# Choosing each expert's rows: a change to the rank and tie stage of a fused tokens, attention and expert-choice kernel

## The chip, the cores and the metric

The kernel runs on 1 core of one Trainium2 chip. The metric is the device time of one execution in microseconds (us); lower is better.

## What is computed

128 images of 176x208 are cut into 143 patches each and projected to 128 numbers; a class token and 32 text tokens join them, which makes 176 tokens an image (22,528 in all). One attention layer follows, and then an expert layer in which each of 8 experts chooses its own 1,024 tokens. The part that matters here is that choice:

```
logits = x_flat @ Wr
probs = jax.nn.softmax(logits, axis=0)
vals, idx = jax.lax.top_k(probs.T, C)
selected = x_flat[idx]
h = jax.nn.gelu(jnp.einsum('ecd,edf->ecf', selected, W1) + b1[:, None, :], approximate=False)
out_e = jnp.einsum('ecf,efd->ecd', h, W2) + b2[:, None, :]
weighted = vals[..., None] * out_e
output = jnp.zeros_like(x_flat).at[idx.reshape(-1)].add(weighted.reshape(-1, Dd))
```

The softmax runs over all tokens, C is 1024, and top_k takes equal probabilities in token order.

## The kernel before, in words

It is one program with five instruction streams (TensorE or PE, VectorE or DVE, ScalarE or ACT, GpSimd or POOL, SyncE or SP) that wait for each other's semaphores. Each stream runs in the order in which its lines stand; nothing reorders them.

1. **Start.** SP's queue loads the patch weights, the pixels of image pairs 0 and 1, the small weights and then the late ones (L437 to L440: helper matrices, `rank_u` and the 2 MB each of W1 and W2). Pair 2's pixels (`load_x`, L400) are queued behind them, once pair 0's buffer is free.
2. **Main loop.** 64 steps, one for each pair of images, do the projection, the attention and the rows that go to DRAM (`out` and `xm_dram`). Behind it DVE makes constants in bfloat16 (L1108 to L1116) and takes the largest logit of each expert.
3. **Search.** 15 steps in which DVE, ACT and PE count how many probabilities reach three candidates and so find the 1024th largest of each expert. It ends with `limit`, one value for each expert (L1206).
4. **Choosing the rows** (L1211 to L1295 on DVE, L670 to L724 on PE). The probabilities `prb` lie as 88 partitions x 8 experts x 256 columns (`HALF` is 88, `COLS` is 256 = `BLK` 2 blocks of 128). Masks `eq` (equal to the limit) and `gt` (above it) are made for all 8 experts. For the ties, PE counts equals inside a column and over columns (`tie_ranks`), DVE scans the column counts (L1225), compares them with `need`, how many equals are wanted (L1231), and adds `gt` to that: `sel`. DVE then takes the difference of neighbouring columns (`dsel`). PE turns both and sums over rows: the chosen rows of each column, the table of prefix differences (`table`, L697), and the rank at which each column begins (`first`, L702). `columns_begun(e)` marks for each of the 1024 ranks which columns have begun, `lookup(e)` multiplies that by the table on PE, and `find_rows(e)` on DVE turns the looked-up prefixes into the 1024 row numbers of expert e. `LOOK = 4` experts are done so before the expert stage; a later one follows each expert.
5. **Experts.** POOL issues the transfers by row number: `gather(e)` is 8 issues (L1412), `add_rows(n)` 4 issues for half an expert (L1422). Its order is fixed: gathers of experts 0, 1, 2; then for each e the gather of e + 3 and the two halves of `add_rows` of e. PE turns gathered rows (`turn_gathered`, L738), makes the value logits (L746), multiplies by W1 (`expert_up`) and W2 (`expert_down`, L771); ACT keeps, applies GELU; DVE splits the inputs (`split_inputs`, L1302 to L1307) and adds the bias and the weight (`weigh`, L1322 and L1327), which makes `y` ready for `add_rows`.

```
for e in range(RING):
    gather(e)
for e in range(E):
    if e + RING < E:
        gather(e + RING)
    add_rows(2 * e)
    add_rows(2 * e + 1)
```

`gather(e)` waits for row numbers (`b_ro`), `add_rows(n)` for `y` (`c_y`), and the first half of expert e also for the landed rows of expert e - 1.

Of the kernel before, what the change touches and what calls it, by code (L numbers as in the profile page):

```python
# [21 lines left out]
HALF = TOK // 2  # L22
# [30 lines left out]
BIG = 1 << 16  # L53
RANKED = (0, 1, 3, 4, 5, 6, 7, 2)
LOOK = 4
# [4 lines left out]
def fusion_program(nc, x, txt, tok_w, tok_b, cls, pos, w_up, b_up, w_e2, w_e2t, b_e2, b_e2t, w_kq, b_kq,  # L60
                   wr, w1, b1, w2, b2, ident, upto, after, before, group, rank, number, out):
# [16 lines left out]
    with ctx:  # L78
# [9 lines left out]
        after_s = sb("after_s", [HALF, HALF])  # L88
        before_s = sb("before_s", [128, 128])
        group_s = sb("group_s", [128, 128])  # L90
# [3 lines left out]
        after_b = sb("after_b", [HALF, HALF], bf16)  # L94
        ones_b = sb("ones_b", [HALF, HALF], bf16)
# [103 lines left out]
        cntg = sb("cntg", [HALF, E])  # L199
        scan = shared[0:HALF, 0:E * COLS].rearrange("p (e c) -> p e c", e=E)  # L200
        gteq = shared[0:HALF, E * COLS:2 * E * COLS].bitcast(bf16).rearrange("p (w e c) -> p w e c", w=2, e=E)
        gt, eq = gteq[:, 0], gteq[:, 1]
        need = sb("need", [HALF, E])
        zero_s = sb("zero_s", [HALF, COLS])
        tie = sb("tie", [HALF, E, COLS], bf16)
        sel = sb("sel", [HALF, E, COLS + 1], bf16)
        dsel = sb("dsel", [HALF, E, COLS], bf16)
        table = sb("table", [128, E, BLK, TW], bf16)
        tot = sb("tot", [128, BLK, E])
# [107 lines left out]
        b_th = sem("threshold_steps")  # L317
        b_gt = sem("above_ready")
        b_ga = sem("above_counted")
        b_eq = sem("equal_ready")  # L320
        b_nd = sem("need_ready")
        b_rk = sem("tie_ranks_done")
        b_sc = sem("scan_steps")
        b_se = sem("sel_ready")
        b_tb = sem("table_done")
        b_ta = sem("table_kept")
        b_pf = sem("first_ranks_done")
        b_fr = sem("first_ranks_kept")
# [59 lines left out]

        def chunk(rows, c):


            return rows[:, STARTS[c]:STARTS[c] + 128]
# [6 lines left out]
        def _(sp):  # L399
# [96 lines left out]
        def _(pe):  # L496
# [178 lines left out]
            pe.wait_ge(b_eq, 1)  # L675
            for e in RANKED[:-1]:
                tie_ranks(e)
            pe.wait_ge(b_gt, 1)
            pe.matmul(B[2][0:HALF, 0:E], ones_s[0:HALF, 0:HALF], cntg[:], start=True,
                      stop=True).then_inc(b_ga, 1)  # L680
            pe.wait_ge(b_nd, 1)
            tie_ranks(RANKED[-1])


            pe.wait_ge(b_se, 1)
            for w in range(2):
                for e in range(E):
                    for b in range(BLK):
                        at = 16 * w + b * E + e
                        last = pe.matmul(B[4][:, at:at + 1], sel[:, e, 1 - w + b * 128:1 - w + (b + 1) * 128],  # L690
                                         ones_b[:, 0:1], start=True, stop=True)
            last.then_inc(b_tb, 1)
            pe.wait_ge(b_se, 2)
            for e in range(E):
# [811 lines left out]
```

## Time and profile before

| | |
|---|---|
| median of 3 runs | 1179.63 us (1179.48 to 1180.28) |
| the profiled execution, its own time | 1181.24 us |
| its span, first to last instruction | 1179.4 us |
| busy: PE, DVE, ACT, POOL | 988.7, 687.7, 678.5, 668.8 us |
| granted PE clock, mean of the span | 0.905 |
| DMA | 99.11 MB, mean 84 GB/s |

Starts are in us from the span's start. The main loop lasts until about 858 us, the search until 933, choosing the first expert's rows until 957; from 958.56 on POOL issues transfers. Busy shares are means over these very different stages, so the stage from 930 on is read by itself. A clock of 1.00 is 2.4 GHz, 0.50 is 1.2 GHz.

### The profile page before, as it was taken

The page shows a single profiled execution, that of the slowest core. Times are in us where ns is not written, and L with a number is a line of the kernel's source. Part 1 is how long each engine was busy: PE and PEld are TensorE (multiplying, and loading weights), DVE is VectorE, ACT ScalarE, POOL GpSimd, SP SyncE. Part 2 cuts the span into 40 slices and gives each one's busy share as a digit, 9 for nine tenths or more (in the row PEclk, how much of TensorE's full clock was granted, in tenths as well). Part 3 has the DMA queues.
Part 4 walks back from the last instruction along what each step waited for, and adds up shares of the span by engine and source line. Part 5 has one row for each costly group of instructions (what it writes and reads, how often), then busy time and mean ns, then how long its engine had stood idle before and what let it go on. Part 6 is the DMA issues. An engine that isn't in the chain of part 4 may idle for free.

```text
span 1179.4 us, 24875 instructions
## 1 busy us (share of the span) xinstructions
PE 988.7 (84%) x6959; PEld 873.9 (74%) x6959; DVE 687.7 (58%) x2305; ACT 678.5 (58%) x1529; POOL 668.8 (57%) x772
## 2 busy tenths in 40 slices
PE   3799999999999999999999999999736639967760
PEld 3688888888888888888888888888624438866650
DVE  1466666666666666666666666666558874522210
ACT  1476776776776776776776776775436305533310
POOL 2565665665665665665665665664100037888875
PEclk9799999999999999999999999999755558988885
DMA  9223323323323323323323323322120001333232
GB/s 341 78 89 111 104 87 107 108 88 105 109 87 107 106 88 107 107 88 105 109 89 102 112 88 106 108 89 55 47 43 0 0 23 50 42 41 39 40 30 27
DMA packets 99249, 99.11 MB, mean 84 GB/s; under 512 B 34322, under 2 KB 89106, under 8 KB 98962
## 3 DMA queue, kind: packets, MB, share of 16 engines
q1 hardware_dynamic: 87954, 90.33, 24.9%
q0 software_dynamic: 11264, 8.40, 5.1%
q8 instruction: 16, 0.26, 0.1%
q14 instruction: 15, 0.12, 0.0%
HBM read 70.69 MB, written 27.98 MB: 84 GB/s over the span
## 4 chain that ended last, share of the span: by engine, by line
PE 63%; POOL 13%; DVE 9%; issue 8%; DMA 3%; SPq 1%; ACT 1%; ACTq 0%; DVEq 0%; POOLq 0%
PE bank L382 12%; PE bank L383 9%; PE bank L384 9%; POOL out L1422 8%; PE bank L563 7%; POOL xs L1412 5%; PE bank L573 4%; PE bank L606 4%; PE bank L528 4%; DVE st L1019 3%; PE bank L607 3%; PE bank L611 2%; PE bank L580 2%; PE bank L609 2%; DVE rest_T L1061 2%
## 5 line engine op out<-in xcount | busy, mean ns | idle before, releaser
L1352 POOL TENSOR_TENSOR parts<-xs,parts 128x858 fp32r<-128x858 f32 x128 | 260.5, 2036 | 306.3 <-ACT parts L800 306.3
L817 ACT ACTIVATE shared<-bank,bup_s 128x352 f32<-128x352 f32 x256 | 134.3, 550 | 105.9 <-PE bank L384 105.9
L382 PE MATMUL bank<-parts 128*128 128x286 f32 (+1 forms) x448 | 148.6, 332 | 25.3 <-POOL parts L1352 14.5
L384 PE MATMUL bank<-parts 128*128 128x286 f32 (+1 forms) x448 | 140.4, 313 | 0.0
L383 PE MATMUL bank<-parts 128*128 128x286 f32 (+1 forms) x448 | 139.8, 312 | 0.0
L1412 POOL DMA_INDIRECT xs<-xm_dram,row x64 | 64.0, 999 | 119.9 <-DVE row L1285 100.7
L800 ACT CAST parts<-xs 128x858 fp32r<-128x858 f32 x128 | 115.3, 902 | 12.8 <-DMA xs<-in_x 12.8
L1422 POOL DMA_INDIRECT out<-lg_y,row x64 | 104.3, 1630 | 26.0 <-issue 18.3
L1364 POOL TENSOR_TENSOR rs<-rs,half_s 128x3 f32<-128x3 f32 x128 | 109.4, 855 | 10.0
L382 PEld LDWEIGHTS bank<-parts 128*128 128x128 f32 x448 | 86.3, 193 | 32.0 <-issue 20.4
L1072 DVE SCALAR_TENSOR_TENSOR h<-bank,rinv,shared 128x136 f32<-128x136 f32 x192 | 57.2, 353 | 87.0 <-PE bank L611 87.0
L563 PE MATMUL bank<-we_s,shared 128*128 128x136 f32 x768 | 99.4, 279 | 0.0
L563 PEld LDWEIGHTS bank<-we_s,shared 128*128 128x128 f32 x768 | 96.5, 190 | 0.0
L382 PE MATMUL bank<-xnT_hi,wup_lo 128*128 128x352 f32 x256 | 90.2, 352 | 1.1 <-DVE xnT_lo L992 1.1
L384 PEld LDWEIGHTS bank<-parts 128*128 128x128 f32 x448 | 86.0, 192 | 2.9
L383 PEld LDWEIGHTS bank<-parts 128*128 128x128 f32 x448 | 86.3, 193 | 2.1
L1019 DVE BATCH_NORM_STATS2 st<-bank 128x6 f32<-128x128 f32 x192 | 44.4, 287 | 72.6 <-PE bank L528 72.6
L836 ACT ACTIVATE xm<-h,shift,rs 128x128 f32<-128x128 f32 x192 | 80.8, 483 | 7.8 <-POOL shift L1371 7.8
L383 PE MATMUL bank<-xnT_hi,wup_hi 128*128 128x352 f32 x256 | 84.0, 328 | 0.0
L384 PE MATMUL bank<-xnT_lo,wup_hi 128*128 128x352 f32 x256 | 83.7, 327 | 0.0
L848 ACT ACTIVATE shared<-bank,nmax 128x176 f32<-128x176 f32 x192 | 75.9, 404 | 12.8 <-DVE nmax L1011 7.4
L606 PE MATMUL bank<-emb,side_T 112*128 112x136 f32 x256 | 56.6, 303 | 29.8 <-DVE rest_T L1061 29.6
(206 smaller groups left out, 2425.0 us busy)
## 6 DMA issues: line engine op xcount, KB each, us to landing
xs<-in_x SPq DMA_DIRECT2D x64, 858.0 KB, 4.6
w_s<-in_w SPq DMA_DIRECT2D x2, 2048.0 KB
out<-h SPq DMA_DIRECT2D x64, 56.0 KB
xm_dram<-xm SPq DMA_DIRECT2D x64, 56.0 KB
out<-h SPq DMA_DIRECT2D x64, 55.5 KB
xm_dram<-xm SPq DMA_DIRECT2D x64, 55.5 KB
shared<-in_txt SPq DMA_DIRECT2D x64, 32.0 KB, 4.2
out<-h SPq DMA_DIRECT2D x64, 32.0 KB
```

Of the source, the lines that this page charges most:

```text
L382: pe.matmul(to, w_lo, x_hi, start=start, stop=False)
L383: pe.matmul(to, w_hi, x_hi, start=False, stop=False)
L384: return pe.matmul(to, w_hi, x_lo, start=False, stop=stop)
L563: last = pe.matmul(B[7][:, c * XD:(c + 1) * XD], chunk(hid[:, 2 + m, :], c), we2_s[:, m, :], start=(m == 0), stop=(m == 1))
L606: pe.matmul(to, side_T[:, m, :], emb[0:SIDE, m, :], start=True, stop=False)
L800: act.copy(xs_hi[:, part, :], xs[:, par, part, :]).then_inc(s_xh, 1)
L817: act.activation(hid[:, m, 0:2 * TOK], UP[m][:, 0:2 * TOK], ACT.Relu, bias=bup_s[:, m:m + 1]).then_inc(s_ra, 1)
L836: last = act.activation(xm[:, par, c, :], h1[:, par, c, 0:D], ACT.Identity, bias=shift[:, 1, c:c + 1], scale=rs2[:, 1, c:c + 1])
L1352: pool.tensor_tensor(xs_lo[:, part, :], xs[:, par, part, :], xs_hi[:, part, :].bitcast(f32), ALU.subtract).then_inc(s_xl, 1)
L1364: pool.tensor_tensor(rs[:, 1, :], rs[:, 0, :], half_s[:, 0:3], ALU.pow).then_inc(s_r[1], 1)
L1412: pool.indirect_dma_start(out=g[:, e % RING, c, :], out_offset=None, in_=xm_dram, in_offset=bass.IndirectOffsetOnAxis(ap=row[:, e, c:c + 1 ...
L1422: pool.indirect_dma_start(out=rows_dram, in_=y[:, n % 4, c, :], in_offset=None, out_offset=bass.IndirectOffsetOnAxis(ap=row[:, e, 4 * q + ...
```

## The change

The tie stage goes. Masks are made for four experts at a time (`compare`), without counting. PE turns each mask and takes prefixes over the 88 rows of a column in one matmul (`prefixes`), ACT keeps the column totals (`keep_totals`), and five small matmuls in bfloat16 give the equals and the rows above before each column and the number above in all (`ranks_before_columns`). DVE turns these into `first` and into how many equals each column may use (`first_ranks`), and from the prefixes into those of the chosen rows (`choose`). PE takes the difference of neighbouring columns with shift matrices (`prefix_changes`), and ACT instead of DVE keeps the table (`keep_table`). The rows of expert 0 are found as soon as the first four experts are through; masks and ranks of experts 4 to 7 come behind them. `LOOK` is 5. A 128x4x128 load, `shifts`, takes the place of the 88x88 `after`.

```diff
-LOOK = 4
+LOOK = 5
+HE = E // 2
...
-            for dst, src in ((upto_s, upto), (after_s, after), (before_s, before), (group_s, group),
+            for dst, src in ((upto_s, upto), (before_s, before), (shifts_s, shifts), (group_s, group),
...
-            def tie_ranks(e):
-                pe.matmul(B[e][0:HALF, 0:COLS], after_b[:], eq[:, e, :], start=True, stop=True)
-                pe.matmul(B[e][0:HALF, COLS:2 * COLS], ones_b[:], eq[:, e, :], start=True,
-                          stop=True).then_inc(b_rk, 1)
...
+            def prefixes(g):
+
+                if g:
+                    pe.wait_ge(b_ch, 2)
+                for w, ready in enumerate((b_eq, b_gt)):
+                    for e in range(g * HE, (g + 1) * HE):
+                        pe.wait_ge(ready, e + 1)
+                        for b in range(BLK):
+                            at = (e % 2 * BLK + b) * HALF
+                            last = pe.matmul(B[2 * w + e % HE // 2][:, at:at + HALF],
+                                             gteq[:, w, e, b * 128:(b + 1) * 128], upto_b[:], start=True, stop=True)
+                        if e % 2:
+                            last.then_inc(b_px, 1)
...
+            def ranks_before_columns(g):
+
+                pe.wait_ge(b_to, 4 * g + 4)
...
+            def prefix_changes(k):
+
+                pe.wait_ge(b_ch, k + 1)
+                if k >= 2:
+                    pe.wait_ge(b_ta, k - 1)
+                of, to = chosen[:, k % 2], table_bank(k)
+                pe.matmul(to[:, :, 0, 0:HALF], change_b, of[:, :, 0, :], start=True, stop=True)
+                pe.matmul(to[:, :, 1, 0:HALF], change_b, of[:, :, 1, :], start=True, stop=False)
+                pe.matmul(to[:, :, 1, 0:HALF], wrap_b, of[:, :, 0, :], start=False, stop=True)
...
+            def keep_totals(g):
+
+                for n in range(4):
+                    act.wait_ge(b_px, 4 * g + n + 1)
+                    act.copy(totals[:, g, n // 2, n % 2 * 2:n % 2 * 2 + 2, :],
...
+            def keep_table(k):
+
+                act.wait_ge(b_df, k + 1)
+                act.copy(table[:, 2 * k:2 * k + 2, :, 0:HALF + 1], table_bank(k)).then_inc(b_ta, 1)
...
+            def compare(g):
+
+                for to, op, ready in ((eq, ALU.is_equal, b_eq), (gt, ALU.is_gt, b_gt)):
+                    for e in range(g * HE, (g + 1) * HE):
+                        dve.tensor_scalar(to[:, e, :], prb[:, e, :], limit[:, e:e + 1], None, op).then_inc(ready, 1)
...
+            def choose(k):
+
+
+                if k >= 2:
+                    dve.wait_ge(b_df, k - 1)
...
+                dve.scalar_tensor_tensor(out=nties[:, m], in0=equal, scalar=-1.0,
+                                         in1=most.unsqueeze(2).to_broadcast([128, 2 * BLK, HALF]),
+                                         op0=ALU.mult, op1=ALU.max).then_inc(b_nt, 1)
+                dve.wait_ge(b_nt, k + 1)
+                dve.tensor_tensor(chosen[:, m].rearrange("p e b n -> p (e b) n"), above, nties[:, m],
+                                  ALU.subtract).then_inc(b_ch, 1)
```

**DVE, from the limits to the first rows.** Of the program before; `shared` holds the masks and the scans, `bank` is what PE left in PSUM:

```order
L1212 TENSOR_SCALAR shared<-prb,limit 88x256 x8
L1215 TENSOR_SCALAR shared,cntg<-prb,limit 88x256 x8
L1225 SCALAR_TENSOR_TENSOR shared<-zero_s,bank 88x256 x7
L1222 TENSOR_SCALAR need<-bank 88x8
L1225 SCALAR_TENSOR_TENSOR shared<-zero_s,bank 88x256
L1231 SCALAR_TENSOR_TENSOR tie<-shared,need,bank 88x256 x8
L1236 TENSOR_TENSOR sel<-tie,shared 88x8x256
L1238 TENSOR_TENSOR dsel<-sel 88x2048
...
L1248 CAST table<-bank 128x4x88
L1254 COPY first<-bank 128x16
L1262 TENSOR_SCALAR begun<-rank_u,first 128x1024 x4
L1272 TENSOR_TENSOR slot<-number_s,bank 128x4 x2
```

Of the program after, the same place on DVE up to the second group's masks:

```order
L1255 TENSOR_SCALAR shared<-prb,limit 88x256 x8
L1264 TENSOR_SCALAR nneed<-bank 128x4
L1267 SCALAR_TENSOR_TENSOR nequal<-bank,nneed 128x8
L1270 TENSOR_TENSOR nlimit<-nneed,nequal 128x8
L1271 TENSOR_TENSOR first<-bank,nequal 128x4x2
L1284 SCALAR_TENSOR_TENSOR nties<-bank,nlimit 128x352
L1288 TENSOR_TENSOR chosen<-bank,nties 128x352
L1296 TENSOR_SCALAR begun<-rank_u,first 128x1024 x2
...
L1306 TENSOR_TENSOR slot<-number_s,bank 128x4 x2
L1312 TENSOR_SCALAR passed,place<-bank,slot 128x88 x8
L1319 SCALAR_TENSOR_TENSOR row<-bank,place 128x4 x2
L1255 TENSOR_SCALAR shared<-prb,limit 88x256 x8
```

The second L1255 line, the masks of experts 4 to 7, stands behind the rows (L1319) of expert 0; L1284, L1288 and L1296 stand twice in the program between the first L1255 and L1306. Behind the second L1255 line come the four small operations again, L1284 and L1288 twice, L1296, and then the rows of expert 1.

**PE, from the masks to the second lookup.** Of the program after (L682 is `prefixes`, L693 to L697 `ranks_before_columns`, L707 to L712 `prefix_changes`, L727 `lookup`), from the masks of the first group on:

```order
L682 MATMUL bank<-upto_b,shared 128x88 x16
L693 MATMUL bank<-totals,before_b 128x8
L694 MATMUL bank<-totals,before_b 128x8
L695 MATMUL bank<-totals,ones_b 128x8
L697 MATMUL bank<-totals,ones_b 128x4 x2
L707 MATMUL bank<-chosen,shifts_b 128x2x88
L708 MATMUL bank<-chosen,shifts_b 128x2x88
L709 MATMUL bank<-chosen,shifts_b 128x2x88
L710 MATMUL bank<-chosen,shifts_b 128x2
L711 MATMUL bank<-chosen,shifts_b 128x2
L712 MATMUL bank<-chosen,shifts_b 128x2
L727 MATMUL bank<-table,begun 128x90 x16
```

The lookup of expert 0 (L727) stands behind one group's work; before, the lookup stood behind the turned selections of all eight experts. The second group's prefixes follow it, then the lookup of expert 1.

## Rows read from the trace of the kernel before

**Rows 1.** The chain of waits from 850 us on, its shares by line.
```profile
by line: POOL out L1422 27.9%; POOL xs L1412 17.7%; issue 16.8%; PE bank L651 6.2%; DMA out<-lg_y,row 3.0%; PE bank L659 2.6%; DVE reach L1144 2.4%; DVE shared L1225 1.4%; ACT folded L898 1.1%; PE bank L771 1.1%; DVE cand L1156 1.0%; DVE sh
```

**Rows 2.** Timeline, POOL: start, duration, line, operation, output and input, [idle before].
```profile
958.56 1.31 POOL L1412 DMA_INDIRECT xs<-xm_dram,row  x1 [100.66 <-DVE row L1285]
...
962.68 1.14 POOL L1412 DMA_INDIRECT xs<-xm_dram,row  x1 [0.30 <-issue]
...
969.34 0.94 POOL L1412 DMA_INDIRECT xs<-xm_dram,row  x1 [0.30 <-issue]
...
1000.21 2.03 POOL L1422 DMA_INDIRECT out<-lg_y,row  x1 [0.30 <-issue]
...
1008.36 1.56 POOL L1422 DMA_INDIRECT out<-lg_y,row  x1 [0.30 <-issue]
...
1170.41 1.56 POOL L1422 DMA_INDIRECT out<-lg_y,row  x1 [0.30 <-issue]
```

**Rows 3.** Timeline, DVE and PE, from the limits to the first rows.
```profile
931.92 0.16 DVE L1199 SCALAR_TENSOR_TENSOR thr_b<-thr_i 128x1 int32<-128x1 int32 x1
932.12 0.23 DVE L1202 COPY spread<-thr_b 128x128 int32<-128x128 int32 x1
...
933.11 2.19 DVE L1212 TENSOR_SCALAR shared<-prb,limit 88x256 bf16<-88x256 f32 x8
...
938.41 4.14 DVE L1225 TENSOR_TENSOR_SCAN shared<-zero_s,bank 88x256 f32<-88x256 f32 x7
...
949.87 1.35 PE L697 MATMUL bank<-upto_b,dsel 88*128 88x88 bf16 x16 [0.25 <-DVE dsel L1238]
...
952.69 1.68 DVE L1262 TENSOR_SCALAR begun<-rank_u,first 128x1024 bf16<-128x1024 uint16 x4
...
953.72 1.36 PE L718 MATMUL bank<-table,begun 128*128 128x90 bf16 x16 [1.28 <-DVE begun L1262]
955.11 0.23 DVE L1272 TENSOR_TENSOR slot<-number_s,bank 128x4 f32<-128x4 f32 x2 [0.75 <-PE bank L718]
...
957.34 0.23 DVE L1285 SCALAR_TENSOR_TENSOR row<-bank,place 128x4 int32<-128x4 f32 x2
```

**Rows 4.** Groups by line and form, 930 to 1000 us: busy us, mean ns.
```profile
L931 ACT COPY numbers<-bank 128x512 f32<-128x512 f32 x6 | 3.3, 587 | 42.6 <-PE bank L738 42.6
...
L1248 DVE CAST table<-bank 128x352 bf16<-128x352 f32 x4 | 2.1, 517 | 1.2 <-PE bank L697 1.2
...
L1322 DVE TENSOR_TENSOR lg_y<-bank,b_s 128x512 f32<-128x512 f32 x2 | 1.4, 692 | 9.7 <-PE bank L771 9.7
...
L934 ACT ACTIVATE vexp<-bank,ngmax 128x8 f32<-128x8 f32 x2 | 0.5, 268 | 4.4 <-PE bank L746 4.4
```

**Rows 5.** The chain of waits at the start: start, us, what.
```profile
16.91 12.46 DMA xs<-in_x
```

**Rows 6.** Stages: busy by engine, granted clock, DMA share, GB/s; 25 to 29.4 us.
```profile
25.00:29.40 4.40, 0.00 (x0) 0.00 (x0) 0.00 (x0) 0.00 (x1) 0.00 (x0) 0.75 1.02 417
```

**Rows 7.** Timeline, DVE and ACT, behind the main loop.
```profile
859.45 0.29 DVE L1126 TENSOR_REDUCE ngown<-bank 128x1 f32<-128x128 f32 x1 [0.63 <-PE bank L641]
...
867.61 1.47 ACT L891 ACTIVATE numbers<-numbers,ngown 128x1408 f32<-128x1408 f32 x1 [8.61 <-DMA numbers<-rest_late]
```

**Rows 8.** Timeline, PE and DVE, from the last early lookup to `y`.
```profile
965.70 1.36 PE L718 MATMUL bank<-table,begun 128*128 128x90 bf16 x16 [2.64 <-DVE row L1285]
...
970.58 1.94 PE L738 MATMUL bank<-ident_s,xs 128*128 128x128 f32 x8 [3.52 <-issue]
...
991.89 0.69 DVE L1327 TENSOR_TENSOR lg_y<-lg_y,val 128x512 f32<-128x512 f32 x1
...
1000.45 0.69 DVE L1327 TENSOR_TENSOR lg_y<-lg_y,val 128x512 f32<-128x512 f32 x1
```

**Rows 9.** Stages again, where the granted clock rises.
```profile
978.50:979.50 1.00, 1.00 (x4) 0.81 (x3) 0.00 (x0) 0.57 (x1) 0.69 (x2) 0.50 0.25 66
979.50:980.50 1.00, 1.00 (x6) 0.83 (x5) 0.00 (x0) 0.87 (x2) 0.90 (x1) 0.99 0.24 66
```

More of the change, by code:

```diff
@@ L60, in fusion_program @@
 def fusion_program(nc, x, txt, tok_w, tok_b, cls, pos, w_up, b_up, w_e2, w_e2t, b_e2, b_e2t, w_kq, b_kq,
-                   wr, w1, b1, w2, b2, ident, upto, after, before, group, rank, number, out):
+                   wr, w1, b1, w2, b2, ident, upto, before, shifts, group, rank, number, out):
     f32, bf16, i32, u16 = mybir.dt.float32, mybir.dt.bfloat16, mybir.dt.int32, mybir.dt.uint16
@@ L681, in _ @@
[L681 to L693, printed above, removed]
@@ L721, in lookup @@
                 last.then_inc(b_lo, 1)
-            for e in range(LOOK):
+            prefixes(0)
+            ranks_before_columns(0)
+            prefix_changes(0)
+            lookup(0)
+            prefix_changes(1)
+            prefixes(1)
+            ranks_before_columns(1)
+            lookup(1)
+            prefix_changes(2)
+            prefix_changes(3)
+            for e in range(2, LOOK):
                 lookup(e)
@@ new lines, in first_ranks @@
+            def first_ranks(g):
+                dve.wait_ge(b_pf, g + 1)
+                equal, above = [B[4][:, w * 2 * HE:(w + 1) * 2 * HE].rearrange("p (e b) -> p e b", e=HE)
+                                for w in range(2)]
+                wanted = nneed[:, g].unsqueeze(2).to_broadcast([128, HE, BLK])
+                dve.tensor_scalar(nneed[:, g], B[4][:, 4 * HE:5 * HE], float(CAP), None, ALU.subtract
+                                  ).then_inc(b_nn, 1)
+                dve.wait_ge(b_nn, g + 1)
+                dve.scalar_tensor_tensor(out=nequal[:, g], in0=equal, scalar=-1.0, in1=wanted, op0=ALU.mult,
+                                         op1=ALU.max).then_inc(b_ne, 1)
+                dve.wait_ge(b_ne, g + 1)
+                dve.tensor_tensor(nlimit[:, g], wanted, nequal[:, g], ALU.subtract)
+                dve.tensor_tensor(first[:, :, g * HE:(g + 1) * HE].rearrange("p b e -> p e b"), above, nequal[:, g],
+                                  ALU.subtract).then_inc(b_fr, 1)
+                dve.wait_ge(b_fr, g + 1)
@@ new lines, in choose @@
+            def choose(k):
+                if k >= 2:
+                    dve.wait_ge(b_df, k - 1)
+                g, m = k // 2, k % 2
+                equal, above = [B[2 * w + m][:, 0:2 * BLK * HALF].rearrange("p (x n) -> p x n", n=HALF)
+                                for w in range(2)]
+                most = nlimit[:, g, 2 * m:2 * m + 2, :].rearrange("p e b -> p (e b)")
+                dve.scalar_tensor_tensor(out=nties[:, m], in0=equal, scalar=-1.0,
[4 more added lines that the diff above has]
+                                  ALU.subtract).then_inc(b_ch, 1)
@@ L1288, in find_rows @@
                 last.then_inc(b_ro, 1)
+            compare(0)
+            first_ranks(0)
+            choose(0)
             columns_begun(0)
-            for e in range(LOOK):
+            choose(1)
+            columns_begun(1)
+            find_rows(0)
+            compare(1)
+            first_ranks(1)
+            choose(2)
+            choose(3)
+            for e in range(1, LOOK):
                 columns_begun(e + 1)
                 find_rows(e)
-                if e + 1 < E // 2:
-                    keep_table(e + 1)
             def split_inputs(e):
@@ L1467 @@
     n = np.arange(128)
+    next_to = (n[:, None] + 1 == n[None, :]).astype(np.float32)
+    ends = ((n[:, None] == 127) & (n[None, :] == 0)).astype(np.float32)
+    shifts = np.stack([np.eye(128, dtype=np.float32) - next_to, -ends, next_to, ends], 1)
     ins = {
```

141 lines of the change are left out of this document (54 added, 87 removed).

## Prediction

> **What bounds the kernel now.** I read three views in this order: the chain of waits, the timeline of POOL, and the timeline of DVE and PE ahead of it. In the chain from 850 us to the end POOL's issues hold 45.6% (27.9 + 17.7) and "issue" 16.8% [rows 1]. The timeline says why: POOL starts its first gather at 958.56, after 100.66 us without work, released by DVE's row numbers; the next ones follow every 1.25 us with 0.30 us between them, and the last scatter starts at 1170.41 [rows 2]. From 958.56 on POOL is the bound, at about 27 us an expert: 8 gathers take 10.8 us (958.56 to 969.34) and 8 scatters twice 8.15 us (1000.21 to 1008.36). So whatever brings the first row numbers earlier moves the whole tail, as long as POOL finds each later input ready. The 24.5 us from 933.11, where the limits are known, to 957.57, the end of the row numbers [rows 3], are what the change rewrites, and in this stretch DVE is nearly always the engine that the others wait for.
>
> **What is removed.** Between the masks and the first lookup (933.11 to 953.72) stand eight masks that also count, eight scans (seven of them 4.14 us), eight comparisons, two passes over all experts, and the prefixes of all eight [rows 3]. All of it was on the path: 20.6 us from the first mask to the lookup.
>
> **What takes its place, to expert 0's rows.** Step by step, each with 0.05 us for the semaphore:
> - Eight masks of one group: 2.19 us, the price of eight masks now [rows 3]. Ends 935.30.
> - PE's prefixes run beside the masks; the last two matmuls remain. Sixteen of the same shape take 1.35 us [rows 3]; two cost 0.40 with the pipe's end. 935.70.
> - ACT keeps four numbers a partition: 0.27 us, as its 8-wide operation [rows 4]. 936.0.
> - PE, five matmuls of at most 8 columns: not in the trace in this form. Below, two 88-column ones, 0.40; above, six, 0.65. I take 0.45, nearer the first since the columns are few. 936.5.
> - DVE, four small operations that wait for each other, 0.20 each (931.92 to 932.12) [rows 3]: 0.80. 937.3.
> - DVE, two passes of 352 elements from PSUM, the new ones on the path. A copy of that size takes 0.52, a two-input pass of 512 takes 0.69 [rows 4]: bounds of 0.52 and 0.69, taken 0.53, 1.10 for both. 938.4.
> - PE, three matmuls of 176 columns (twice 0.08) and three of 2: 0.85 with the hand-over. 939.25.
> - ACT keeps 356 numbers: between 0.27 for 8 and 0.59 for 512 [rows 4], taken 0.50. 939.8.
> - The lookup as now 1.36, beginning at 939.85 instead of 953.72. While it runs, DVE finishes two markings of begun columns (0.84 each [rows 3]) and the second choice (1.10), from 938.4 to 941.2, just as the lookup ends. DVE and the PE-ACT route are level here; neither saves anything alone.
> - Finding the rows: 2.46 (955.11 to 957.57) [rows 3], and 0.99 to POOL's start [rows 2]. POOL starts at 944.75 instead of 958.56: **-13.8 us**. If every small step costs its upper bound, -12.8; its lower one, -14.4.
>
> **What is added elsewhere.** The new load has 128x4x128 numbers of 4 bytes, 262 KB, and replaces 31 KB (88x88). It stands in SP's queue ahead of W1 and W2, and behind these stand pair 2's pixels, which take 12.46 us to land [rows 5] with all DMA engines busy (1.02) at 417 GB/s, while no compute engine works [rows 6]. 231 KB more at that rate are 0.55 us, and nothing covers them: everything behind, the main loop included, begins later. Bounds: nothing if another wait is hiding there, 1.1 if the packets go at half pace. **+0.55 us**. DVE's extra constants behind the main loop (under 1.5 us by the 512-element price) cost nothing: `ngown` is ready at 859.74 and ACT starts at 867.61, released by a DMA [rows 7]. If that cover went, they would cost their time.
>
> **Whether POOL's later inputs are ready.** Row numbers of expert 1: DVE ends expert 0's at 943.7, then 2.19 (masks), 1.25 (PE, ACT, PE), 0.80, 2.20 (two choices), 0.84 to 1.1 (begun columns), 2.46 (rows): 953.5, at POOL 954.5. POOL wants them 10.8 us after its start, at 955.5. Spare: 1.0 us. Experts 2, 3 and 4 follow every 4.0 us (three lookups from 953.72 to 965.70 [rows 3, 8]) and POOL takes 10, so these are early. Then `y`. The lookup of expert 4 now precedes the expert stage, so PE turns the first gathered rows at about 963.0 instead of 970.58, 7.5 us earlier and not 13.8. `y` was ready at 992.58 and 1001.14 [rows 8] and POOL wanted it at 1000.21 and 1008.36 [rows 2]; now 985.1 and 993.6 against 986.4 and 994.5. Spare: 1.3 and 0.9 us. Later halves gain on POOL (8.6 us each against 13.5), so nothing else gets near.
>
> **POOL beside a busy DVE.** A gather takes 1.14 us instead of 0.94 where a marking runs beside it [rows 2]; I count one or two such in either program, difference nothing. The second group's masks are new company for POOL's first gathers. They move 256 elements in 0.27 us where a marking moves 1024 in 0.42 [rows 3], so they aren't the fast form that was seen to delay POOL, and I price them at nothing. The Trainium skill (SBUF — State Buffer, "Who interferes with whom") has VectorE's tensor_scalar in a two-port mode shut GpSimd out for the whole instruction. By that rule, were the masks in such a mode, the sum would lose the overlap below.
>
> **Sum.** -13.8 + 0.55 = -13.25. The profiled execution takes 1181.24 us (span 1179.4 and 1.8 around it), so 1168.0 for such a one; the median of the runs is 1179.63, 1.6 lower, and gives **1166.4 us**.
>
> **Rivals.**
> 1. *POOL waits once*, for expert 1's rows or for the first `y`. For it: three margins of 1.3 us or less, built from some fifteen steps. Against it: they exist at all, and a wait costs only what exceeds them. Gain shortened by 0.5 to 3 us: 1167 to 1169.5.
> 2. *The gain is that of the expert stage.* The granted clock rises from 0.50 to 0.99 at 979.5, in the first `expert_up` [rows 9]. If it rises later against the new start, or the second `y` trails, POOL is held back to what PE gains: 7.5 - 0.55 = 7.0, so 1172.7. Against it: the same kind of work leads up to it as before.
> 3. *The masks hold POOL.* They end at 945.9, POOL would start at 944.75: 1.1 us, 1167.5.
> 4. *Slower.* The clock stays at 0.50 in several experts. A half expert takes 8.56 us at full clock (992.58 to 1001.14 [rows 8]), a whole one up to 34 at half, against POOL's 27. Each expert so spent costs 7 us; two give the whole gain back, three make 1187. Against it: the clock was at full from 979.5 on while the work came as densely [rows 9].
> 5. *It doesn't do what it says*: expert 0 waits for the second group after all. Its lookup and its rows stand ahead of the second group's masks on both engines, so only the start-up cost without the gain would remain, 1180.
>
> **How the numbers follow.** Forecast 0.60, rival 1 0.24, rival 2 0.07, rival 3 0.04, rival 4 0.03, rival 5 0.02. The low end takes the lower bounds of the small steps and no start-up cost (-14.4: 1165.2) and a little for what I left out, 1164.8. The high end takes rival 1 whole and the upper bounds, 1170.4. Left out are rivals 2, 4 and 5 and the tails of the forecast. Some 0.2% (2.4 us) is what a measurement of this kernel tells from no change. Faster by more: forecast and rivals 1 to 3, 0.95; within it: rival 5, 0.02; slower: rival 4, 0.03.
>
> **What would show it.** POOL's first gather about 13.2 us earlier in its trace (near 945.3, the start-up in it) and its idle before each issue 0.30 up to the last gathers: the forecast. A longer idle before the ninth gather released by DVE's rows, or before the first scatter released by `y`: rival 1 or 2, by its length. Pair 2's pixels landing in 13.0 instead of 12.46 us: the start-up term. First scatters on time but later ones waiting for `y`, with the clock at 0.50: rival 4. I am wrong if the first gather moves by less than 12 us, or if POOL has lost over 3 us in waits by the first scatter.

## The result, and the profile after

The changed kernel takes 1168.01 us (median of 4 runs, 1165.36 to 1169.74) against 1179.56 us of the kernel before on the same chip (4 runs, 1178.42 to 1180.28): a ratio of 0.9901, with a 95% interval of 0.9876 to 0.9926. It is 11.55 us faster, where 13.25 were forecast. The profiled execution took 1169.63 us with a span of 1167.5, against 1181.24 and 1179.4. The runs lie in two pairs (1165.4 and 1166.4; 1169.6 and 1169.7); in the two executions of this kernel that were profiled (this one and `again` below) the difference arises ahead of the limits, where the change touches only a load at the start and a few constants. So all that follows is counted from the copy of the limits, at 932.91 us in the profile of before and at 933.07 in that of after.

The chain of waits of the changed kernel from 850 us on, its shares by line, as in [rows 1] (lines of the gathers and scatters are now L1454 and L1464):

```profile
by line: POOL out L1464 28.3%; issue 13.9%; POOL xs L1454 8.1%; PE bank L654 6.4%; DMA out<-lg_y,row 4.1%; PE bank L662 2.7%; DVE reach L1184 2.4%; DVE passed L1312 2.4%; PE bank L790 2.3%; PE bank L765 1.9%; PE bank L727 1.7%; PE bank L382
```

The gathers' share has fallen from 17.7% to 8.1%, and two lines of PE's expert stage (L790 and L765), its lookup (L727) and DVE's row counts (L1312) now stand among the first: the chain no longer runs along POOL from its first gather. POOL's own timeline shows where it left POOL (start, duration, line, operation, [idle before and its releaser]):

```profile
944.32 1.21 POOL L1454 DMA_INDIRECT xs<-xm_dram,row  x1 [86.27 <-DVE row L1319]
...
954.59 0.94 POOL L1454 DMA_INDIRECT xs<-xm_dram,row  x1 [0.30 <-issue]
...
964.99 1.35 POOL L1454 DMA_INDIRECT xs<-xm_dram,row  x1 [0.30 <-issue]
966.64 1.56 POOL L1454 DMA_INDIRECT xs<-xm_dram,row  x1 [0.30 <-issue]
...
985.95 0.95 POOL L1454 DMA_INDIRECT xs<-xm_dram,row  x1 [0.30 <-issue]
988.10 1.63 POOL L1464 DMA_INDIRECT out<-lg_y,row  x1 [1.21 <-DVE lg_y L1369]
...
996.65 1.56 POOL L1464 DMA_INDIRECT out<-lg_y,row  x1 [1.31 <-DVE lg_y L1369]
...
1158.52 1.56 POOL L1464 DMA_INDIRECT out<-lg_y,row  x1 [0.30 <-issue]
```

Read against [rows 2]: the first gather starts 14.24 us earlier, the last scatter 11.89. The ninth gather (954.59), the first for expert 1, waits for nothing. But the first scatters of expert 0's two halves now wait for `y` (1.21 and 1.31 us of idle where an issue alone takes 0.30), and gathers last up to 1.56 us instead of 0.94.

From the limits to the first rows, in time order; this is what answers to [rows 3]:

```profile
933.07 0.16 DVE L1246 COPY limit<-bank 88x8 int32<-88x8 int32 x1 [0.46 <-PE bank L644]
933.26 2.19 DVE L1255 TENSOR_SCALAR shared<-prb,limit 88x256 bf16<-88x256 f32 x8
...
935.87 0.16 ACT L948 CAST totals<-bank 128x4 bf16<-128x4 f32 x1 [0.36 <-PE bank L682]
...
936.19 0.19 PE L697 MATMUL bank<-totals,ones_b 128*128 128x4 bf16 x2
936.42 0.16 DVE L1264 TENSOR_SCALAR nneed<-bank 128x4 f32<-128x4 f32 x1 [0.97 <-PE bank L697]
...
937.10 0.53 DVE L1284 SCALAR_TENSOR_TENSOR nties<-bank,nlimit 128x352 f32<-128x352 f32 x1
937.66 0.52 DVE L1288 TENSOR_TENSOR chosen<-bank,nties 128x352 bf16<-128x352 f32 x1
...
938.76 0.17 PE L712 MATMUL bank<-chosen,shifts_b 128*128 128x2 bf16 x1
...
938.96 0.46 ACT L955 CAST table<-bank 128x356 bf16<-128x356 f32 x1 [2.93 <-PE bank L712]
...
939.48 1.38 PE L727 MATMUL bank<-table,begun 128*128 128x90 bf16 x16 [0.55 <-ACT table L955]
...
943.12 0.23 DVE L1319 SCALAR_TENSOR_TENSOR row<-bank,place 128x4 int32<-128x4 f32 x2
943.27 2.35 DVE L1255 TENSOR_SCALAR shared<-prb,limit 88x256 bf16<-88x256 f32 x8
```

The steps stand in the order that the prediction gave them. From the limits to POOL's first gather it is 11.25 us, 25.65 before: **-14.4 us** on this path. The second group's masks (943.27) begin behind expert 0's rows, and POOL starts its first gather in their middle.

Where the waits for `y` come from, the stages of the expert part show (busy us of PE, PEld, DVE, ACT and POOL with their counts, granted clock, DMA share, GB/s):

```profile
971.00:973.00 2.00, 2.00 (x7) 1.52 (x6) 0.00 (x0) 1.13 (x2) 1.48 (x2) 0.58 0.20 57
973.00:975.00 2.00, 1.13 (x11) 0.90 (x9) 0.21 (x1) 1.88 (x4) 1.39 (x3) 1.00 0.14 41
975.00:977.00 2.00, 2.00 (x16) 2.00 (x15) 1.97 (x3) 1.06 (x1) 1.70 (x2) 0.77 0.11 33
977.00:979.00 2.00, 2.00 (x7) 1.61 (x7) 0.57 (x2) 1.69 (x3) 1.70 (x2) 0.50 0.19 51
979.00:981.00 2.00, 2.00 (x6) 1.61 (x5) 0.00 (x0) 1.23 (x2) 1.39 (x3) 0.50 0.16 47
981.00:983.00 2.00, 2.00 (x8) 1.62 (x7) 0.00 (x0) 1.08 (x2) 1.70 (x2) 0.52 0.22 66
983.00:985.00 2.00, 2.00 (x20) 2.00 (x20) 0.00 (x0) 0.29 (x1) 1.39 (x3) 1.00 0.12 33
```

The granted clock rises to 1.00, but from 973 to 975 us PE is busy for only 1.13 of 2.00 us, and by 977 it is back at 0.50 (1.2 GHz), where it stays until about 983, although PE is busy all the time. In the kernel before it rose at 979.5 [rows 9] and was still at 1.00 in the same view of 981 to 985 us, although PE had the same pause there:

```profile
981.00:983.00 2.00, 1.14 (x11) 0.90 (x9) 0.30 (x1) 1.97 (x5) 1.59 (x2) 1.00 0.22 66
```

So a pause of this size does not bring the fall by itself; what else it takes, no run here shows. Of the changed kernel, the turning of expert 0's first gathered rows on PE and the last step of `y` on DVE:

```profile
961.76 1.94 PE L757 MATMUL bank<-ident_s,xs 128*128 128x128 f32 x8
...
987.13 0.69 DVE L1369 TENSOR_TENSOR lg_y<-lg_y,val 128x512 f32<-128x512 f32 x1
```

From the turn (961.76) to `y` (987.82) it is 26.06 us; before it was 22.00 (970.58 to 992.58 [rows 8]). Of the 4.06 us more, 0.9 stand in the first half's product, since the clock rose 10.9 us behind the turn where it had risen 8.9 behind it, and 2.4 in the second half's product, which ran at 0.50 throughout (5.27 us instead of 2.86).

### The profile page after: what moved, and what is told of

Same layout as the page of the kernel before. It is cut to its first block, busy times and chain, and to the rows that moved or that the text cites. A ratio compares the mean times of both kernels' runs of the same rounds, so it can differ in the third digit from the quotient of the medians.

```text
span 1167.5 us, 24858 instructions
## 1 busy us (share of the span) xinstructions
PE 988.3 (85%) x6953; PEld 872.0 (75%) x6953; DVE 678.3 (58%) x2286; ACT 681.7 (58%) x1541; POOL 669.5 (57%) x772
## 4 chain that ended last, share of the span: by engine, by line
PE 66%; POOL 11%; DVE 9%; issue 8%; DMA 3%; ACT 1%; SPq 1%; ACTq 0%; DVEq 0%; POOLq 0%
PE bank L382 12%; PE bank L383 10%; PE bank L384 10%; POOL out L1464 8%; PE bank L566 8%; PE bank L576 4%; PE bank L609 4%; PE bank L531 4%; DVE st L1057 3%; PE bank L610 3%; PE bank L614 2%; PE bank L583 2%; POOL xs L1454 2%; PE bank L612 2%; DVE rest_T L1099 2%
## 5 line engine op out<-in xcount | busy, mean ns | idle before, releaser
L1454 POOL DMA_INDIRECT xs<-xm_dram,row x64 | 65.3, 1020 | 105.5 <-DVE row L1319 86.3
L1464 POOL DMA_INDIRECT out<-lg_y,row x64 | 103.6, 1618 | 27.7 <-issue 17.7
```

The lines of the kernel that those rows point to most:

```text
L1454: pool.indirect_dma_start(out=g[:, e % RING, c, :], out_offset=None, in_=xm_dram, in_offset=bass.IndirectOffsetOnAxis(ap=row[:, e, c:c + 1 ...
L1464: pool.indirect_dma_start(out=rows_dram, in_=y[:, n % 4, c, :], in_offset=None, out_offset=bass.IndirectOffsetOnAxis(ap=row[:, e, 4 * q + ...
```

## The experiments

One table ahead of them; each row is one profiled execution. The first column is when the limits were copied, the others count from there or from the first gather, in us.

| kernel | limits at | limits to first gather | first gather to first scatter | limits to end of span |
|---|---|---|---|---|
| before | 932.91 | 25.65 | 41.65 | 246.5 |
| before_again | 933.19 | 25.65 | 41.76 | 246.7 |
| changed | 933.07 | 11.25 | 43.78 | 234.4 |
| again | 930.33 | 11.28 | 43.65 | 234.5 |
| look_4 | 933.70 | 11.28 | 43.10 | 232.5 |
| both_first | 931.01 | 17.69 | 42.21 | 239.3 |
| fill_pe | 932.49 | 11.28 | 41.49 | 231.7 |
| load_x4 | 934.48 | 11.25 | 43.68 | 234.1 |
| shifts_last | 933.43 | 11.26 | 43.70 | 234.3 |
| late_away | 926.15 | 11.26 | 43.63 | 234.4 |
| late_and_fill | 924.66 | 11.27 | 41.72 | 232.2 |

Two executions of one kernel agree within 0.2 us in the last three columns and differ by up to 3 us in the first.

**again**: the changed kernel, unedited.

> The changed kernel once more, nothing edited. Theory A (the clock): of its four times two were near 1165.9 and two near 1169.7 us; in the profiled one, of the upper pair, the granted clock fell back to 0.50 in the second half of expert 0's first product and POOL waited 0.9 us and 1.0 us beyond its usual 0.30 for the first two halves of y. So a profile of the lower pair should show the clock at 1.00 there, idle of 0.30 before both first scatters, and POOL's first gather at the same place (944.3 within 0.5). Theory B (the start): the two levels come from the start or the main loop; then the first gather itself stands 3 to 4 us apart between a lower and an upper execution, and the waits for y stand in both.

Measured: 1169.54 us (1166.9 to 1170.23), ratio 0.9912 (0.9895 to 0.9929). Its profiled execution has a span of 1164.8, 2.7 us less than the first one, and the same waits for `y` (1.20 and 1.33 us). Both executions take 234.4 to 234.5 us behind the limits. So the two pairs of times do not come from the expert stage, and theory A, which put them there, falls. Theory B fits: the first gather itself stands 2.71 us earlier, where 3 to 4 were expected. What differs is the start (first row maxima at 47.77 us against 48.87) and the last pairs (from 806 to 858 us the granted clock is 0.89 here and 0.82 in the first execution). What sets the clock there stays open.

**look_4**: the lookup of expert 4 goes back behind the first half of expert 0, so that PE turns the gathered rows one lookup earlier.

```
-LOOK = 5
+LOOK = 4
```

> LOOK is 4 again, all else as changed: the rows of expert 4 are found behind the first expert's second half and not ahead of the expert stage. One lookup and one finding of rows (4.0 us) leave the way of PE and DVE to the first expert. If the waits for y are what the fifth early lookup costs (theory A), y comes 3.5 to 4 us earlier, POOL's idle before the first scatters is 0.30, and the upper level goes: all times between 1165 and 1168 us. If the early fifth lookup costs nothing (theory B), the two levels stay and the median is within 1 us of the changed kernel's 1168.

Measured: 1167.12 us (1165.87 to 1168.36), ratio 0.9886 (0.9868 to 0.9904). POOL's first scatters wait for nothing:

```profile
944.98 1.21 POOL L1454 DMA_INDIRECT xs<-xm_dram,row  x1 [86.44 <-DVE row L1319]
...
988.08 1.63 POOL L1464 DMA_INDIRECT out<-lg_y,row  x1 [0.30 <-issue]
...
995.67 1.56 POOL L1464 DMA_INDIRECT out<-lg_y,row  x1 [0.30 <-issue]
```

PE turns expert 0's rows 13.45 us after the first gather (958.43) instead of 17.44. The clock falls back here too, and from there to `y` (984.43) it is 26.00 us, as in the changed kernel; the earlier start alone makes up for it. Behind the limits it takes 1.9 us less. From the first gather to the first scatter it is still 43.10 us against 41.65 before, and this rest is longer gathers: the 32 of them sum to 33.28 us, 31.84 before. One of the four times, 1168.36, lies above the range of theory A. The intervals of the two ratios still touch; the verdict rests on the waits that are gone.

**both_first**: the masks, ranks and choices of experts 4 to 7 go ahead of the first lookup, as in the order before, with the new ranking kept. (PE's order changes alike.)

```
             choose(0)
-            columns_begun(0)
             choose(1)
-            columns_begun(1)
-            find_rows(0)
             compare(1)
             first_ranks(1)
             choose(2)
             choose(3)
-            for e in range(1, LOOK):
+            columns_begun(0)
+            for e in range(LOOK):
                 columns_begun(e + 1)
                 find_rows(e)
```

> The masks, ranks and choices of experts 4 to 7 stand ahead of the first lookup again; the new way of ranking stays. By the prices in the changed kernel's trace (masks 2.2, PE to ACT to PE 1.1, small operations 0.8, two choices 2.0, and the markings that no longer run beside the lookup, together 7.7 us) POOL's first gather comes at about 952. Theory A (POOL's first gather sets the end, waits for y only take back): y is 2.7 us later, POOL wants it 7.7 later, so the waits go; the time is the lower level plus 7.7, 1173 to 1175 us. Rival (the expert stage's start sets the end): plus 2.7, 1168 to 1172 us.

Measured: 1174.12 us (1172.42 to 1175.96), ratio 0.9954 (0.9938 to 0.9969). From the limits to the first gather it is 17.69 us. So of the 14.4 us on the path the ranking without scans gives 25.65 - 17.69 = 8.0, and the deferral of the second group 17.69 - 11.25 = 6.4. The second group's part is the time from its masks to its last choice in DVE's timeline of this kernel, with the pauses for PE in it:

```profile
937.03 2.18 DVE L1253 TENSOR_SCALAR shared<-prb,limit 88x256 bf16<-88x256 f32 x8
940.17 0.16 DVE L1262 TENSOR_SCALAR nneed<-bank 128x4 f32<-128x4 f32 x1 [0.97 <-PE bank L697]
...
942.40 0.53 DVE L1286 TENSOR_TENSOR chosen<-bank,nties 128x352 bf16<-128x352 f32 x1
```

937.03 to 942.93 is 5.9 us. The rest of the 6.4 is the first group's second choice, 0.9 us that no longer run beside the table, less 0.4 us between the last choice and the lookup. The expectation had priced all this at 7.7. And with POOL 6.4 us later nothing waits for `y`, as theory A has it: of those 6.4 us only 4.9 reach the end (239.3 against 234.4).

**fill_pe**: 22 matmuls of 512 columns, whose results nothing reads, follow the lookups of experts 1, 2 and 3 in PE's program.

```
+            def fill(count):
+                for k in range(count):
+                    pe.matmul(B[2 + k % 2][:, 0:512], ident_b[:], reach[:, 1, 0:512], start=True, stop=True)
+
+            fill(6)
             for e in range(2, LOOK):
                 lookup(e)
+                fill(6 if e == 2 else 10 if e < LOOK - 1 else 0)
```

> 22 matmuls whose result nothing reads are put into PE's idle stretches behind the lookups of experts 1, 2 and 3 (three gaps of about 2.6 us), so that the granted clock is up before the first gathered rows are turned. Theory A: the clock is at 0.99 or 1.00 from about 956 us on, the turning, the value logits and the first product run at full clock, y comes 4 to 6 us earlier, POOL's idle before the first scatters is 0.30, and all times lie between 1165 and 1168 us; the lookups may be up to 1.7 us later while the clock is still low, which POOL does not feel. Theory B: the two levels stay.

Measured: 1166.86 us (1165.58 to 1167.38), ratio 0.9887 (0.9868 to 0.9905). The stages and POOL's first scatters:

```profile
961.00:963.00 2.00, 1.52 (x14) 1.52 (x14) 1.97 (x14) 0.43 (x1) 1.39 (x3) 1.00 0.15 39
963.00:965.00 2.00, 0.43 (x4) 0.34 (x4) 1.97 (x3) 1.52 (x2) 1.70 (x2) 1.00 0.18 47
965.00:967.00 2.00, 1.69 (x4) 1.40 (x5) 0.72 (x3) 0.04 (x2) 1.70 (x2) 0.50 0.15 47
967.00:969.00 2.00, 2.00 (x7) 1.53 (x7) 0.00 (x0) 1.37 (x2) 1.39 (x3) 0.65 0.12 37
```

```profile
943.77 1.21 POOL L1461 DMA_INDIRECT xs<-xm_dram,row  x1 [86.32 <-DVE row L1326]
...
985.26 1.63 POOL L1471 DMA_INDIRECT out<-lg_y,row  x1 [0.30 <-issue]
...
993.43 1.56 POOL L1471 DMA_INDIRECT out<-lg_y,row  x1 [0.30 <-issue]
```

The clock is up before the expert stage. It did not stay at 1.00, as theory A had it: it falls once, behind a stretch in which PE is busy for 0.43 of 2.00 us (963 to 965), is back by 969 and stays. From the turn (959.64) to `y` (981.34) it is 21.70 us instead of 26.06, and the lookups ahead of the turn are quicker too (it starts 15.87 us after the first gather, not 17.44). `y` is ready 37.57 us after the first gather instead of 43.50, and the waits are gone. The gathers take no longer here than in the kernel before (31.70 us for the 32). Together with look_4 this separates the two parts of the cause: without the extra matmuls the way from the turn to `y` takes 4.4 us longer (1.8 against the other execution with them, late_and_fill below), and the lookup ahead of the turn delays it by 4.0; for waits of 0.9 and 1.0 us, taking either away is enough. As with look_4, the interval of the ratio touches that of the changed kernel, and the verdict rests on the waits and on the time behind the limits (231.7 against 234.4).

**load_x4**: the start-up term. The input of the shift matrices is four times as large; DVE reads the first quarter.

```
-        shifts_s = sb("shifts_s", [128, 4, 128])
+        shifts_s = sb("shifts_s", [128, 16, 128])
-            dve.tensor_copy(shifts_b[:], shifts_s[:])
+            dve.tensor_copy(shifts_b[:], shifts_s[:, 0:4, :])
-        "shifts": shifts,
+        "shifts": np.tile(shifts, (1, 4, 1)),
```

> The shift matrices come from an input that holds them four times over: the load that the change adds is 1 MB (128x16x128 numbers) instead of 262 KB, in the same place of SP's queue, and nothing else differs (DVE reads the first quarter). Theory Q, the prediction's start-up step: the queue is full when pair 2's pixels are issued, so 786 KB more at the 415 GB/s of the stretch from 25 to 29.4 us are 1.9 us: pair 2's pixels land near 31.2 us instead of 29.3, and the time is about 1.9 us over that of the changed kernel, 1171.4. Rival S, slack in the queue ahead of them (the stretch from 10 to 15 us moved 280 GB/s before the change and 328 after, while SP issued small loads every 0.48 us): the first 0.3 to 0.6 us of it hide, so landing near 30.7 and a time 1.3 us over. Rival N: the pixels do not wait for this queue at all; landing stays at 29.3 and the time too.

Measured: 1170.32 us (1169.23 to 1171.1), ratio 0.991 (0.9895 to 0.9926). In the chain of waits at its start, and, for comparison, in that of the changed kernel (start, us, what):

```profile
17.01 13.93 DMA xs<-in_x
```

```profile
17.27 12.06 DMA xs<-in_x
```

Pair 2's pixels land at 30.94 instead of 29.33 us (29.14 in the other execution): 1.6 to 1.8 us for 786 KB, between theory Q (1.9) and S (1.4). Against the landings in fill_pe and both_first (29.51 and 29.68) it is 1.3 to 1.4, so the two aren't told apart by the landing. From 12 to 14 us the queue moved 361 GB/s here and 268 in the changed kernel, so part of the added bytes did go where it was not full, which speaks for S. The bytes ahead of these pixels do count; rival N falls. The time itself is 0.8 us above that of the unedited kernel in another comparison, within the scatter of the start.

**shifts_last**: the same ten loads, with the shift matrices last instead of third.

```
-            for dst, src in ((upto_s, upto), (before_s, before), (shifts_s, shifts), (group_s, group),
+            for dst, src in ((upto_s, upto), (before_s, before), (group_s, group),
...
-                             (b2_s, b2)):
+                             (b2_s, b2), (shifts_s, shifts)):
```

> The same ten late loads as in the changed kernel, but the shift matrices come last of them, behind W2 and b2, instead of third. All bytes still stand ahead of pair 2's pixels. Theory H (the 231 KB that the change adds found a hole: from 12 to 14 us, while SP issues loads of 5 to 64 KB every 0.48 us, the queue moved 156 GB/s before the change and 268 GB/s with the shift matrices there, 224 KB more in 2 us): with the shift matrices at the end the hole is back, the stretch from 12 to 14 us falls to 150 to 180 GB/s, and pair 2's pixels land about 0.5 us later, at 29.7 to 29.9 where the changed kernel had 29.14 and 29.33. Rival B (only the sum of the bytes counts): the landing stays at 29.1 to 29.4. The landing moved between executions with SP's first issues by some tenths, so the rate from 12 to 14 us tells more than the landing.

Measured: one execution, 1169.83 us. The stretch from 12 to 14 us, first in the changed kernel, then in this one, then in the second profile of before:

```profile
12.00:14.00 2.00, 0.10 (x1) 0.00 (x0) 0.30 (x1) 0.30 (x4) 0.00 (x0) 1.00 0.95 268
```

```profile
12.00:14.00 2.00, 0.00 (x0) 0.00 (x0) 0.27 (x1) 0.27 (x3) 0.00 (x0) 1.00 0.75 182
```

```profile
12.00:14.00 2.00, 0.81 (x4) 0.46 (x2) 0.18 (x1) 0.18 (x2) 0.00 (x0) 1.00 0.62 155
```

The hole is back (182 GB/s): theory H holds for the rates, which were 156 and 155 in the two profiles of before and 268 and 297 in those of the changed kernel. So in its own place the added load went where the queue was not full. (In look_4 it was 184, with the matrices third: SP's issues ran about 1 us later there.) Whether it would have cost its 0.55 us at the end of the row isn't settled: the pixels land at 29.74, later than in the changed kernel (29.33 and 29.14), but fill_pe and both_first, with the matrices third, landed at 29.51 and 29.68, and the second profile of before at 29.73.

**before_again**: the kernel before, once more.

> The kernel before, unedited, for how much its start and its last pairs move between two executions. If the profile shown of it is typical: pair 2's pixels land within 0.4 us of 29.37, the limits come at 930 to 934, 25.6 us from the limits to the first gather, 246.5 from the limits to the end, and no wait before the first scatters.

Measured: 1181.72 us in one execution; 25.65 us from the limits to the first gather, 246.7 to the end, no wait ahead of the first scatters, pixels at 29.73 us. The profile of before was typical.

**late_away**: the ten late loads are issued behind the pixels of pairs 2 to 4 instead of ahead of pair 2's (the loop over them becomes a function and is called in the main loop's third step).

```
+            def late_loads():
+                for dst, src in ((upto_s, upto), (before_s, before), (shifts_s, shifts), (group_s, group),
...
+                    sp.dma_start(dst[:], src).then_inc(s_w2, 16)
...
                     load_txt(t + 4, par)
+                if isinstance(t, int) and t == -1:
+                    late_loads()
```

> The ten late loads (the selection's constants and the experts' weights, 5.2 MB) are issued from the main loop's third step, behind the pixels of pairs 2 to 4, instead of ahead of pair 2's. Nothing else differs. Theory Q (pair 2's pixels wait for the bytes ahead of them): they are issued at 17.3 us and have 0.88 MB of their own, 2.1 us at 415 GB/s, with little in front, so they land near 21 instead of 29.3; what waits for them (ACT's cast, POOL's difference, the first pair's normalization behind it) begins up to 8 us earlier, and with the time taken to land where other waits show up I expect 5 to 8 us off the whole: 1161.5 to 1164.5, with limits at 925 to 928 us instead of 930 to 933.7, and the 234.4 us from there to the end unchanged. Rival N: the start waits for something else (POOL's queue, the clock): under 2 us off.

Measured: 1161.48 us (1159.62 to 1162.79), ratio 0.9833 (0.9819 to 0.9846). Pair 2's pixels land 4.4 us behind their issue at 17.11, near 21.5 us. What waited for pair 2's pixels was pair 0: POOL forms the differences of pair 2 ahead of pair 0's normalization. In the changed kernel (first fence) that was at 32.28 us, right behind the pixels' difference; here at 26.59, released by DVE:

```profile
30.33 2.00 POOL L1394 TENSOR_TENSOR parts<-xs,parts 128x858 fp32r<-128x858 f32 x1 [7.12 <-ACT parts L819]
32.28 0.20 POOL L1404 TENSOR_TENSOR rs<-mv,eps_s 128x3 f32<-128x3 f32 x1
```

```profile
26.59 0.19 POOL L1407 TENSOR_TENSOR rs<-mv,eps_s 128x3 f32<-128x3 f32 x1 [1.56 <-DVE mv L1070]
...
926.15 0.16 DVE L1249 COPY limit<-bank 88x8 int32<-88x8 int32 x1 [0.45 <-PE bank L647]
```

The 5.7 us between the two are still there behind 900 us of main loop and search, as far as the scatter of the start lets one say: the limits come at 926.15, 6.9 us before those of the first profile and 4.2 before the earliest of any kernel with the loads in front. Behind the limits nothing changes (234.4). Theory Q, in its upper part.

**late_and_fill**: this edit and that of fill_pe together.

> The edit of late_away and that of fill_pe together (22 extra matmuls, whose results nothing reads, behind the lookups of experts 1 to 3). The two act in different stages, so their gains should add: start 5 to 8 us earlier, limits to end 231.7 instead of 234.4 us: 1159 to 1162. If the clock in the expert stage depends on what came long before, or if the late loads run into the pairs of the main loop, less: above 1163.

Measured: 1159.35 us (1159.09 to 1162.73), ratio 0.9826 (0.9813 to 0.984), the fastest median of all here: 21.2 us below the kernel before (1180.52 on that chip). The gains of the two edits add in the trace (limits at 924.66, 232.2 us from there); in the ratios its interval overlaps that of late_away, so the fill's part is shown by the stage and not by the total.

The clock did not do here what it did in fill_pe. It rose at about 946 us and fell in a wait of 1.77 us, as there in one of 1.88, but stayed at 0.50 for some 6.7 us (956.4 to 963.1), through the whole product of the first half. The stretch that holds the end of this:

```profile
960.00:970.00 10.00, 9.13 (x39) 7.47 (x39) 2.75 (x4) 6.79 (x10) 7.57 (x8) 0.67 0.17 46
```

From the turn (952.32) to `y` (976.53) it is 24.21 us, where fill_pe had 21.70; in six executions without the extra matmuls and with the new order (the changed kernel, again, look_4, load_x4, shifts_last, late_away) it is 25.9 to 26.1. So the fill shortens this way by 1.8 to 4.4 us and starts it 1.0 to 1.6 us earlier behind the first gather, and either execution has waits of almost nothing left; the second half's first scatter is released by `y` again, without cost:

```profile
977.65 1.72 POOL L1474 DMA_INDIRECT out<-lg_y,row  x1 [0.31 <-issue]
...
985.36 2.09 POOL L1474 DMA_INDIRECT out<-lg_y,row  x1 [0.38 <-DVE lg_y L1379]
```

## Why the prediction was right, and where its steps were off

The forecast was -13.25 us and 1166.4; measured were -11.55 and 1168.01, within the range of 1164.8 to 1170.4. The account of the profiled executions: -14.4 on the path, +1.2 for longer gathers, +0.9 for the first wait, +0.2 net behind the first scatter (the second wait of 1.0 among shorter scatters), 0.2 for limits that came later. That is -11.9, the difference of the spans (1179.4 and 1167.5). The 1.2 and the 0.9 are no two causes: `y` was ready 43.50 us behind the first gather, so with gathers as short as before POOL would have waited 2.1 us and the first scatter would stand where it is. Against the forecast, the path gave 0.6 more, the start-up term of 0.55 was not seen, and POOL's inputs took 2.1 that the sum had at nothing; that these partly cancelled is luck, and the range held the time because rival 1 was in it.

**The path to the first gather: the mechanism was right, the size at its bound.** With the 0.16 us taken out by which the limits came later:

| step ends | forecast | measured |
|---|---|---|
| eight masks | 935.30 | 935.29 |
| ACT's totals | 936.0 | 935.87 |
| five narrow matmuls | 936.5 | 936.22 |
| four small DVE operations | 937.3 | 936.90 |
| two choosing passes | 938.4 | 938.02 |
| three shifts and their three ends | 939.25 | 938.77 |
| ACT's table | 939.8 | 939.26 |
| expert 0's rows | 943.7 | 943.19 |
| POOL's first gather | 944.75 | 944.16 |

Every step is right within 0.15 us, but nearly all the small errors have one sign: hand-overs and a dozen narrow operations were each taken a little too dear, the five narrow matmuls below their lower bound of 0.40 (0.35 with the hand-over in it). The sum's lower bound, -14.4, is what came. The choosing passes, which had only neighbouring rows and were taken at 0.53 each, were met (0.53 and 0.52).

**The start-up term: "nothing covers them" was wrong.** Pair 2's pixels landed at 29.37 and 29.73 us in the two profiles of before, and at 29.14 to 29.68 in four executions with the added load in third place (30.59 in look_4, where SP's issues ran about 1 us later): no cost is seen beyond the scatter of some tenths. The term was sized from the stretch where the queue is full [rows 6], but the load is not issued there. Where it is issued, SP issued small loads every 0.48 us and the queue moved 156 GB/s, and 2 us of the 112 GB/s that the shift matrices added hold 224 of their 231 net KB. The price per byte was about right (load_x4: 786 KB in 1.3 to 1.8 us), the place was not looked at (shifts_last).

**The inputs that POOL waits for.** Expert 1's rows were right: ready at 952.48 (forecast 953.5), no wait. The margin of `y` was wrong: "985.1 and 993.6 against 986.4 and 994.5" took over the 22.0 us from the turn to `y` of the kernel before. The turn came even earlier (961.76, forecast 963.0), but those 22.0 became 26.06, and `y` came at 987.82 for a POOL that was ready at 987.20. What rival 2 named (the clock rising later against the new start, and the second `y` trailing) happened in small, 0.9 of the 4.06 us, with the price of rival 1, whose 1167 to 1169.5 hold the measured time. That the clock would fall again behind its rise, which is most of the rest, was in neither: they asked when it rises.

**"Difference nothing" for POOL beside a busy DVE** was 1.2 us: the first 32 gathers sum to 33.07 us, 31.84 before. The second group's masks were priced rightly: POOL started in their middle, and of its first two gathers one took 1.21 and one 0.95 (1.31 for the first one before [rows 2]); rival 3 falls. What was left out are DVE's passes that split expert 0's inputs. Both programs have them beside gathers, and it is where they fall within an issue that differs: the gathers lose some 2.2 us to them in the changed kernel (1.35 and 1.56 us at 964.99 and 966.64, 1.15 at 968.51, 1.34 and 1.55 at 974.96 and 976.61), some 0.9 before (1.56 at 984.53, 1.09 at 974.32). One of the passes of the changed kernel:

```profile
966.17 1.22 DVE L1349 TENSOR_TENSOR parts<-numbers,parts 128x1024 fp32r<-128x1024 f32 x1
```

The Trainium skill (SBUF — State Buffer, "Who interferes with whom") lets a DVE operation with two SBUF inputs keep GpSimd from reading SBUF; the trace agrees as far as the gather at 966.64 goes, which lies beside such a pass (966.17, 1.22 us) and takes 0.62 us longer than 0.94.

**Rivals 4 and 5** fell: the clock was at 1.00 again from 983 us on, and expert 0's rows stand ahead of the second group's masks.

## What to carry to other kernels

When a consumer is moved forward by more than its producer, price the producer's stretch by its clock as well as by its work: the same way from the turn to `y` took 21.7 to 26.1 us here, by the clock that it met, and a margin under the difference is no margin. Price a load by the state of the queue at the place where it is issued, not by the stretch where it is missed; and look at what stands behind a row of early loads that are needed late: ten of them cost more here (some 7 us) than half of what the rewritten stage gave. A sum of many small steps, each rounded up, errs in one direction; take the bound that the rows give rather than the middle.

## What the runs showed of the hardware that was not expected

- The granted clock fell from 1.00 to 0.50 soon after it had risen, although PE was wholly busy at the time of the fall and behind it; ahead of it lay two microseconds in which PE was busy for 1.13. The Trainium skill (TensorE: Matmul & The Clock Gate, "HAM oscillation — how this bites in real kernels") tells of this with long waits for transfers between pieces of work; here no such wait lay between them, only gaps of less than a microsecond in all. The kernel before had the same gaps at 1.00 (1.14 of 2.00 us busy, 981 to 983) and no fall. Matmuls whose results nothing reads brought the rise forward (to about 951 us in fill_pe and 946 in late_and_fill, instead of 972.6), but did not keep the clock from falling: it fell in waits of 1.88 and 1.77 us and was at 0.50 again for 3.2 and 6.7 us. What brings the fall about when PE's pauses are shorter isn't shown.
- A queue can stand part empty while SP issues without a pause: loads of 5 to 64 KB every 0.48 us moved 155 to 182 GB/s from 12 to 14 us (before, before_again, shifts_last), where the large ones behind them moved some 370 to 460 in stretches of 2 us.
- A gather issue of 0.94 us took up to 1.56 beside DVE's two-input pass of 1024 elements (966.64 in the changed kernel), and 1.09 or 1.10 where the pass began during the issue (974.32 before, 972.62 in fill_pe).
